# Attention scores placed 24 steps ahead instead of 22, a head's maxima transposed two steps later, and operand loads placed elsewhere

## The edit

It changes the order of steps, and for one operand the grain of its load; what is computed stays as it is. `AHEAD` goes from 11 to 12, so that the scores are issued 24 steps before the probabilities of the same tile and not 22. `mrow` comes four steps behind the last scores of its head and not two. The eight `wpart` loads are spread: those of half 0 over steps 1, 3, 11 and 12 and not 1 to 4, those of half 1 over 5, 7, 9 and 11 and not 1 and 2; `ctload`, `xrload` and `xbo` of the start of the projection come seven to eight steps later. One mark of the pace is added. In the feed-forward network the operand block 0 of the second batch is loaded in two halves with a semaphore each, the splits of the third one come later, and the loads of the down weights (`tload`) are placed otherwise where the next product's weight is a sum of four blocks.

```diff
--- before.py
+++ after.py
@@ -16,7 +16,7 @@
 LAG = 3
 LEAD = 48
 PACE = 3
-AHEAD = 11
+AHEAD = 12
 EPS = 1e-5
 SCALE = HD ** -0.5
 POOL_PL = (1, 4, 7, 10, 13)
@@ -29,6 +29,7 @@
 FIRST = [(0,), (1,), (2, 3), (4, 5), (6, 7)]
 PARTS = [[(0, 0)], [(1, 1), (0, 1), (0, 0)], [(1, 1), (0, 1)], [(0, 1), (0, 0)], [(1, 1), (0, 1), (0, 0), (1, 0)], [(1, 0)], [(1, 1)]]
 TAKEN = [0, 2, 4, 6, 8, 10, 11, 11, 11]
+TAKEN_4 = [0, 2, 4, 6, 7, 9, 11, 11, 11]
 PLACE = [(0, 1, 2, 3, 4, 5, 6), (1, 2, 4)]
 WHOLE = (0, 3, 5, 6)
 
@@ -153,8 +154,8 @@
                 defer(5, "nload", 1, 3)
             if c == B * KT - 1 and what == 1 and half == 1:
                 for n in range(4):
-                    defer(1 + n, "wpart", 0, n)
-                defer(12, "oready", 0)
+                    defer((1, 3, 11, 12)[n], "wpart", 0, n)
+                defer(14, "oready", 0)
             yield from bank()
             for k in range(KT):
                 step("qk", c, what, half, k)
@@ -194,13 +195,13 @@
 
         if b == 0:
             for n in range(4):
-                defer(1 + n // 2, "wpart", 1, n)
-            defer(14, "oready", 1)
+                defer(5 + 2 * n, "wpart", 1, n)
+            defer(17, "oready", 1)
             until("qkst", B * KT - 1, 1, 1)
-            defer(6, "ctload", 1)
-            defer(8, "xrload", 2)
-            defer(18, "xbo", 2)
-            defer(20, "ctload", 2)
+            defer(14, "ctload", 1)
+            defer(15, "xrload", 2)
+            defer(25, "xbo", 2)
+            defer(27, "ctload", 2)
         for t in range(TT):
             n = TT * b + t
             for half in range(2):
@@ -278,7 +279,7 @@
         step("a", j, t, half)
         if t == TT - 1 and half == 1:
             step("mm", j)
-            defer(2, "mrow", j)
+            defer(4, "mrow", j)
 
     step("xload", 0)
     loaded(0)
@@ -312,7 +313,7 @@
             until("qkst", 0, what, half)
     step("ones")
 
-    marks = [(0, 104), (66, 382), (130, 670), (190, 956), (238, 1184), (262, 1280), (326, 1566), (390, 1854), (432, 2046), (456, 2144), (512, 2376)]
+    marks = [(0, 104), (66, 382), (130, 670), (190, 956), (238, 1184), (262, 1280), (326, 1566), (390, 1854), (432, 2046), (456, 2144), (464, 2166), (512, 2376)]
 
     def target(s):
         for (s0, w0), (s1, w1) in zip(marks, marks[1:]):
@@ -454,7 +455,7 @@
         if i < 3:
             then(2 + 2 * i, 5, ("nload", 3, 2 * i + 2), ("nload", 3, 2 * i + 3))
     for m, at_, hi, lo in ((0, (NU - 1, 1), (NU - 1, 3), (NU - 1, 4)), (1, (NU - 1, 2), (NU - 1, 4), (NU - 1, 5)),
-                           (2, (NU - 1, 4), (NU - 1, 6), (NU, 0))):
+                           (2, (NU - 1, 4), (NU, 0), (NU, 1))):
         then(*at_, ("bload", PLACE[1][m]))
         then(*hi, ("bhi", 1, m))
         then(*lo, ("blo", 1, m))
@@ -525,8 +526,9 @@
             step("hsp", v + 2)
         if v == 0:
             step("hin", 3)
+        taken = TAKEN_4 if q < 6 and len(PARTS[q + 1]) == 4 else TAKEN
         if q < 6:
-            for f in range(TAKEN[j], TAKEN[j + 1]):
+            for f in range(taken[j], taken[j + 1]):
                 if q or f > 1:
                     step("tload", CH * (q + 1) + f)
                     if len(PARTS[q + 1]) > 1:
@@ -626,6 +628,13 @@
     return of_block(b, PLACE[b].index(q))
 
 
+def block_parts(q):
+
+    if q not in WHOLE:
+        return []
+    return [slice(0, 2), slice(2, 4)] if q == 0 else [slice(0, 4)]
+
+
 def of_down(q, j, n=0):
 
     return (0, 0, DP, 2 * DP, 4 * DP, 5 * DP, 6 * DP)[q] + (2 * j + n if q == 3 else j) + 1
@@ -683,7 +692,7 @@
         "d_ys0", "d_ys1", "d_ys2", "a_e", "v_e", "d_bs", "a_bh", "v_bl", "d_g0", "d_g1", "g_s", "a_gh", "v_gl",
...
 SEMS += [f"d_wo{half}{n}" for half in range(2) for n in range(2)]
-SEMS += [f"d_b{q}" for q in range(7)] + [f"d_h{i}" for i in range(3)] + [f"d_yi{i}" for i in range(4)] + [f"d_n{t}" for t in range(TT)]
+SEMS += ["d_bk"] + [f"d_b{q}" for q in range(7)] + [f"d_h{i}" for i in range(3)] + [f"d_yi{i}" for i in range(4)] + [f"d_n{t}" for t in range(TT)]
 
 
 def program(nc, x, wqkv, bqkv, wo, bo, wgu, wt, wd, ident, out):
@@ -1002,12 +1011,14 @@
                     for i, (w, x_) in enumerate(terms):
                         r = of_operand(u, w)
                         pe.wait_ge("v_gl", r)
-                        if b and x_ in WHOLE:
-                            pe.wait_ge(f"d_b{x_}", 32)
-                        else:
+                        if not (b and x_ in WHOLE):
                             pe.wait_ge("v_bl", of_block_of(b, x_))
                         sl = (r - 1) % RING
                         for k in range(4):
+                            if b and x_ in WHOLE and k == 0:
+                                pe.wait_ge(f"d_b{x_}", 32)
+                            elif b and x_ == 0 and k == 2:
+                                pe.wait_ge("d_bk", 32)
                             m = product3(bk[:, :], gh[sl][:, k, :], gl[sl][:, k, :], bh[x_][:, k, :], bl[x_][:, k, :], 4 * i + k,
                                          4 * i + k == 4 * len(terms) - 1)
                     m.then_inc(s["p_g"], 1)
@@ -1793,9 +1804,11 @@
                     q, = at_
                     sp.wait_ge("d_bs", 176 * 4)
                     sp.wait_ge("p_g", block_free(1, q))
-                    copy((bl if q in WHOLE else braw)[q][:, :, :], b_d[:, q, :, :], f"d_b{q}")
-                    if q in WHOLE:
-                        copy(bh[q][:, :, :], b_d[:, 7 + WHOLE.index(q), :, :], f"d_b{q}")
+                    if q not in WHOLE:
+                        copy(braw[q][:, :, :], b_d[:, q, :, :], f"d_b{q}")
+                    for n, k in enumerate(block_parts(q)):
+                        copy(bl[q][:, k, :], b_d[:, q, k, :], f"d_b{q}" if n == 0 else "d_bk")
+                        copy(bh[q][:, k, :], b_d[:, 7 + WHOLE.index(q), k, :], f"d_b{q}" if n == 0 else "d_bk")
 
                 elif what == "gin":
                     u, = at_
```

## The computation

```python
def attn(x, attn_qkvw, attn_qkvb, attn_ow, attn_ob):
    B, S, H = x.shape                      # 2, 1024, 1024
    qkv = (x @ attn_qkvw + attn_qkvb).reshape(B, S, 3, HEADS, hd)
    ...
    scores = jnp.einsum('bhqd,bhkd->bhqk', q, k) * scale
    probs = jax.nn.softmax(scores, axis=-1)
    ctx = jnp.einsum('bhqk,bhkd->bhqd', probs, v)
    ...
    return ctx @ attn_ow + attn_ob
...
def ffn(x, W_gate, W_up, W_down):
    up = xt @ W_up.T
    gate = jax.nn.silu(xt @ W_gate.T)
    y = gate * up @ W_down.T
...
x = x + attn(_layernorm(x), ...)
x = x + ffn(_layernorm(x), ...)
```

## Baseline

| | before |
|---|---|
| median of 3 runs | 3058.1 us (3057.67 to 3060.13) |
| the profiled execution | 3057.83 us, span 3056.0 us |
| TensorE (PE) matmuls | 2988.3 us busy, 98% |
| VectorE (DVE) | 2313.7 us busy, 76% |
| ScalarE (ACT) | 1663.4 us busy, 54% |
| GpSimd (POOL) | 1173.0 us busy, 38% |
| transfers | 453.83 MB, mean 149 GB/s |

### One profiled run, no edit

How to read it: one execution, slowest core, us unless ns; L and a number is a source line. 1 busy time by engine, 2 the same in 40 slices (tenths; PEclk the granted TensorE clock), 3 DMA queues, 4 the chain that set the end, 5 groups by cost and what they waited for, 6 DMA issues and landing times.

```text
span 3056.0 us, 39069 instructions
## 1 busy us (share of the span) xinstructions
PE 2988.3 (98%) x13728; PEld 2342.8 (77%) x13728; DVE 2313.7 (76%) x3415; ACT 1663.4 (54%) x3039; POOL 1173.0 (38%) x848
## 2 busy tenths in 40 slices
PE   7999999998999999999999999999999999999999
PEld 7777777766777777776667878888878888888787
DVE  6899989898899898998797478866566556555653
ACT  2578777777788877787676043333333333332221
POOL 0234334333444344343332234444344444435630
PEclk9999999999999999999999999999999999999999
DMA  3334333343353534444744836532442223757874
GB/s 118 114 105 133 103 123 118 112 150 93 110 154 109 152 119 132 153 121 135 228 143 133 273 111 204 188 112 103 182 169 103 104 104 116 243 184 248 261 241 134
DMA packets 301923, 453.83 MB, mean 149 GB/s; under 512 B 31712, under 2 KB 175200, under 8 KB 291872
## 3 DMA queue, kind: packets, MB, share of 16 engines
q1 hardware_dynamic: 301728, 451.34, 46.5%
HBM read 306.00 MB, written 144.70 MB: 147 GB/s over the span
## 4 chain that ended last, share of the span: by engine, by line
PE 82%; DVE 11%; DMA 2%; ACT 2%; issue 1%; POOL 1%; SPq 1%; ACTq 0%; DVEq 0%
PE ps L865 19%; PE ps L866 19%; PE ps L867 19%; PE ps L937 6%; PE ps L956 6%; PE ps L968 6%; PE ps L973 6%; DVE mx L1316 4%; DVE pl L1338 3%; DVE wl L1288 1%; POOL traw L1587 1%; ACT ph L1096 1%; SPq L1602 1%; ACT pu L1095 1%; PE ps L898 1%
## 5 line engine op out<-in xcount | busy, mean ns | idle before, releaser
L1095 ACT ACTIVATE pu<-ps 128x512 f32<-128x512 f32 x1024 | 617.0, 603 | 331.7 <-PE ps L956 328.8
L1519 POOL TENSOR_TENSOR pl<-pu,ph 128x512 fp32r<-128x512 f32 x315 | 425.6, 1351 | 935.3 <-ACT ph L1096 934.9
L1316 DVE TENSOR_REDUCE mx<-ps 128x1 f32<-128x512 f32 x1024 | 696.6, 684 | 106.5 <-PE ps L937 96.3
L1096 ACT ACTIVATE ph<-ps 128x512 fp32r<-128x512 f32 x1024 | 615.9, 601 | 0.0
L1338 DVE TENSOR_TENSOR pl<-pu,ph 128x512 fp32r<-128x512 f32 x709 | 548.8, 775 | 53.1 <-ACT ph L1096 49.2
L865 PE MATMUL ps<-bh,gh 128*128 128x512 f32 x1208 | 472.1, 391 | 6.4 <-DVE bl L1401 2.5
L867 PE MATMUL ps<-bl,gh 128*128 128x512 f32 x1208 | 471.4, 390 | 0.0
L866 PE MATMUL ps<-bh,gl 128*128 128x512 f32 x1208 | 471.2, 390 | 0.0
L937 PE MATMUL ps<-kst,qst 96*128 96x512 f32 x1024 | 414.9, 405 | 21.1 <-DVE mx L1316 16.6
L956 PE MATMUL ps<-qst,kst 98*128 98x512 f32 x1024 | 409.1, 400 | 5.2 <-ACT ph L1096 3.1
L968 PE MATMUL ps<-ph,vt 128*65 128x512 f32 x1024 | 411.4, 402 | 0.6 <-ACT uu L1102 0.6
(11 more groups left out here) (142 smaller groups left out, 5243.0 us busy)
## 6 DMA issues: line engine op xcount, KB each, us to landing
graw<-in_wgu SPq DMA_DIRECT2D x42, 1024.0 KB, 5.0
sraw<-a_d SPq DMA_DIRECT2D x56, 704.0 KB, 4.9
wraw<-in_wqkv SPq DMA_DIRECT2D x24, 1024.0 KB, 5.0
qst<-q_d SPq DMA_DIRECT2D x192, 128.0 KB, 2.9
kst<-k_d SPq DMA_DIRECT2D x192, 128.0 KB, 3.1
a_d<-hs SPq DMA_DIRECT2D x88, 256.0 KB, 2.2
traw<-in_wd SPq DMA_DIRECT2D x77, 256.0 KB, 5.2
tt<-in_wd SPq DMA_DIRECT2D x77, 256.0 KB, 5.3
```

What stands on the lines that cost most here:

```text
L1095: e.activation(pu[sl][:, :], bk[:, :], ACT.Exp, scale=SCALE).then_inc(s["a_p"], 1)
L1096: e.activation(ph[sl][:, :], bk[:, :], ACT.Exp, scale=SCALE).then_inc(s["a_ph"], 1)
L1316: e.reduce_max(mx[:, j % 2, t, half:half + 1], ps[2 + bank_of["a", j, t, half]][:, :], AX.X).then_inc(s["v_mx"], 1)
L1519: e.tensor_tensor(pl[sl][:, :], pu[sl][:, :], ph[sl][:, :], ALU.subtract).then_inc(s["g_pl"], 1)
```

## Forecast, written ahead of the run

TensorE, busy for 1502.3 of attention's 1540 us, bounds the kernel; savings of 7.5 + 4.5 + 1 + 1 = 14 us, less some 2 us for small new waits, give 3046 us, 8 times in 10 within 3036 to 3057.

## Timing with the edit

About level: a run takes 0.16% less time than it did.

The kernel after takes 3052.37 us (median of 17 runs) against 3057.88 us for the kernel before, run beside it. The ratio is 0.9984, with a 95% interval of 0.9977 to 0.999: about 5 us faster, 0.16%. The forecast was 3046 us, some 12 us faster.

The account below looks back on a forecast made before the run.

Parts of the forecast that it names:

- Wo's loads: At the crossing from projections to Wo, spreading the loads returns about two thirds of waits and lower-clock loss, 7.5 us.
- The feed-forward part: At the second batch, block 0 in halves saves 1 of 1.8 us, the later third split about 1 us.
- The transpose's wait: In attention, two more steps of 1.5 us cover the transpose's waits for VectorE's last maximum, saving 4.5 of 6.0 us.
- the waits for maxima before scores: In attention, TensorE's waits for maxima before scores, 16.6 us, from which nothing was taken as saved.
- small new waits: Some 2 us subtracted from the summed gain of 14 us; no place in the kernel named.
- The way to a slower time that was named: In attention, stacks needed 3 us earlier; two heads wait 3 us more, displaced loads cost 4 us: 3068 us; slower 0.10.

## Afterwards

### Why the prediction was right in sign and range, and more than twice too large

**Main cause.** The change makes the kernel 5 us faster because the transfers at Wo's loads hold TensorE up for less time: with these loads alone placed otherwise, the kernel took 3053.64 us, 0.9989 of before. The feed-forward part probably helps by 1 to 2 us. It is only 5 us because the longer lead of the scores (24 steps and not 22, with the transpose of the maxima four steps behind) brings nothing and costs 2 to 5 us. The forecast was 12 us and named a range of 3036 to 3057 us. That held, but the 0.16% lie within the 0.2% to which it gave a chance of 0.13. With Wo's loads and the feed-forward part but without the longer lead, the kernel took 3048.99 us, 0.9976 of before. With everything it took 3052.37 us, 0.9984. With the longer lead alone it took 3064.44 us, 1.0016.

**Wo's loads: 7.5 us forecast, 3.4 to 5.8 measured.** The step was that the saturated transfers cost 4.0 us for stacked K, 2.1 us for the maxima and 5.1 us of clock, and that two thirds of it return. The mechanism is right. In the profile after, the waits are 1.7 and 1.2 us, the clock is 1.00 in both stretches, and the last eight heads take 183.1 us and not 188.9. Alone, the placing of these loads gave 3.4 us. What the term left out is that a load moved away from one transfer lands on another. Alone, the placing removed the wait for K, made that for the maxima 3.5 us, and left the clock at 0.71 and 0.94 in the two stretches of 10 us from 1510 us on. So some 3.5 of the 5.1 us of clock and 3.5 of the 6.1 us of waits stayed.

**The transpose's wait: 4.5 us forecast to be saved, and this is the step that failed.** It said that two steps of 1.5 us cover a wait of at most 1.1 us. But the profile after has 7.7 us of it in place of 6.0. The scores end two steps earlier and the transpose comes two steps further behind them, so it stands in the same step of a head as before, with VectorE as far behind as before. The prediction said this itself, that the transfer behind the transpose starts no later, and didn't draw the conclusion. There VectorE has an unfinished maximum of the next head, and the transpose needs the PSUM bank of that score. The name of the releaser changed from the reduced maxima to a score's maximum, and eleven heads wait in both traces: head 25, numbered from 0, for 0.87 us before and 0.76 after, head 41 for 1.09 and 1.18. The row had been read as slack in a dependence, where it was the backlog of an engine that is busy for 1380 of 1540 us.

**What the lead costs.** The prediction put the waits for maxima before scores, 16.6 us, down as unchanged, and allowed 2 us for all small new waits. Heads 22 to 55 grew from 831.8 to 836.3 us. Of these 4.5 us, 1.7 are a fall of the clock (0.89 and 0.94 from 700 to 720 us, 1.00 before). With such falls taken off, four traces without the longer lead have 831.3 to 831.8 us here, and the kernel after and the one with the lead alone 834.6 and 834.9 us. So the lead costs 3 us. Most of it is ahead of the scores, where TensorE loses 17.8 us in this stretch and not 15.5; ahead of the transposes it is 6.9 and not 6.6.

At Wo's loads the lead gives back some 1.5 us when they are spread, and where they are not, K comes 8.3 us late and not 4.0. So it costs 2 us or more as part of the change and 5 us alone.

Putting back VectorE's reduction of a head's 16 maxima (170 ns) to its step before, with the lead kept, brings the stretch to 832.9 us, or 831.2 without the clock, and the kernel to 3046.09 us. So the cost hangs on where small work stands in VectorE's order, not on the distance of the scores. The transpose's place matters still more: two steps earlier, the kernel took 3066.69 us and the transpose waited for 17.2 us.

How 170 ns can cost microseconds is seen in single instructions. This is VectorE with the longer lead alone, as start, duration and instruction; `pl` is the low part of the probabilities, `mx` the maximum of a score tile, and the line numbers are those of the kernel before:

```profile
895.63 0.74 DVE L1359 SCALAR_TENSOR_TENSOR cl<-ca,bqkv_c,ch 128x512 fp32r<-128x512 f32 x1
896.29 1.78 DVE L1338 TENSOR_TENSOR pl<-pu,ph 128x512 fp32r<-128x512 f32 x1
898.00 1.28 DVE L1316 TENSOR_REDUCE mx<-ps 128x1 f32<-128x512 f32 x2
```

GpSimd at that time computes another of the low parts:

```profile
896.01 1.51 POOL L1519 TENSOR_TENSOR pl<-pu,ph 128x512 fp32r<-128x512 f32 x1 [2.83 <-ACT ph L1096]
```

and TensorE's next score (L937), behind a matmul of `p` (L956), stands waiting for the maximum:

```profile
897.72 0.39 PE L956 MATMUL ps<-qst,kst 98*128 98x512 f32 x1
898.73 0.51 PE L937 MATMUL ps<-kst,qst 96*128 96x512 f32 x1 [0.62 <-DVE mx L1316]
```

With the lead as before (Wo's loads alone changed, which leaves this stretch as it was), the same operations on VectorE and GpSimd are:

```profile
895.09 0.74 DVE L1359 SCALAR_TENSOR_TENSOR cl<-ca,bqkv_c,ch 128x512 fp32r<-128x512 f32 x1
895.74 0.68 DVE L1338 TENSOR_TENSOR pl<-pu,ph 128x512 fp32r<-128x512 f32 x1
896.35 1.28 DVE L1316 TENSOR_REDUCE mx<-ps 128x1 f32<-128x512 f32 x2
```

```profile
895.96 1.62 POOL L1519 TENSOR_TENSOR pl<-pu,ph 128x512 fp32r<-128x512 f32 x1 [2.11 <-ACT ph L1096]
```

Here VectorE starts 0.22 us ahead of GpSimd and takes 0.68 us. There it starts 0.28 us behind and takes 1.78 us, so that the two maxima behind it come 1.1 us later against the operation ahead of it, and TensorE sits idle for 0.62 us. Who starts first decides, and 0.5 us of shift is enough to swap them. In heads 22 to 55, some 90 operations of VectorE were slowed before, by 46.7 us together, and some 90 after, by 53.0 us; each of them overlaps an operation of GpSimd, and all but two have two SBUF inputs. The maxima, which read PSUM, were never slowed: 636 to 694 ns over 1024 of them, while `pl` ranged from 615 to 2759 ns. The Trainium skill (SBUF — State Buffer, "Who interferes with whom") says that a VectorE instruction with two SBUF inputs contends with a GpSimd instruction that reads SBUF, and that whichever issues first holds the shared port for its whole length. This trace agrees, with 0.68 us ahead of GpSimd and 1.78 us behind it. Before, in heads 22 to 55, it holds both ways at the median: VectorE's low parts took 0.68 us when they began first (29 of them) and 0.91 us, up to 2.76, when GpSimd was at work (84), and GpSimd's took 1.65 us when VectorE was at work on two SBUF inputs (38) and 1.29 us otherwise (132).

That these collisions carry the lead's cost is in part only argued. Their sum rose by 6.3 us with the lead while the stretch grew by 3 us beside the clock, but with the reduction put back the sum stayed at 51.5 us and the stretch still lost its cost. It may depend on which of them falls ahead of a maximum that TensorE needs at once; no run here singles that out. No kernel without GpSimd's share was run, so the cause is settled only down to VectorE's order.

**The feed-forward part: 2 us forecast, 2.1 us by the ratio of that part alone.** The wait for block 0 fell from 1.8 to 0.3 us. The size agrees, though the measurement's interval includes none and 1.7 us of what the traces show at the start of the second batch are a fall of the clock.

**The way to a slower time that was named** was K coming late for scores that are two steps further ahead. With the lead alone it happened, once: the wait grew from 4.0 to 8.3 us. With Wo's loads spread as well, it was 1.7 us.

### What to carry to other kernels

A wait named after one dependence can be the backlog of a busy engine. Before counting it as saved by distance, ask what else the waiting instruction needs, here a shared PSUM bank, and what its engine's supplier is doing at the step where it will stand; if the step stays the same, so does the wait. Where VectorE and GpSimd work side by side on SBUF, a reordering of a sixth of a microsecond is worth an experiment by itself: one such move gave 6.3 us here, more than the whole change. A stage's difference between two traces is read only after the falls of the clock in it are set aside; here they were 1.7 of 4.5 us in one stage and 3.4 of 5.8 us in another. And when loads are spread, look at what they land on.

### What was unexpected of the hardware

A VectorE operation with two SBUF inputs took 1.78 us and not 0.68 when it started 0.28 us behind an operation of GpSimd. About a sixth of VectorE's low parts in heads 22 to 55 (some 65 of 375) were slowed, with and without the change. A stall of TensorE is also longer than the idle time in the rows. Matmuls of 512 columns start 0.23 us apart and are shown 0.39 us long, so a delay of up to 0.16 us between starts shows as no idle time, and a longer one shows as shorter by that much. With the longer lead alone, 0.62 us of idle time at 898.73 us stand between starts that are 1.01 us apart, which is 0.78 us more than 0.23.
